# Routed slots of an expert layer: fours of tiles, weight-stationary singles, deeper slot rings

### Which function is being tuned?

```python
x = x + xattn(layernorm(x), ctx_768, ...)          # x: 4 x 1024 x 256, fp32
xf = layernorm(x).reshape(T, D)                    # T = 4096 tokens, D = 256
w, idx = top_k(softmax(xf @ gate_w.T), 2)          # E = 8 experts
w = w / sum(w)
routed = sum_e comb[t, e] * ((silu(xf @ eg[e].T) * (xf @ eu[e].T)) @ ed[e].T)   # H = 512
x = x + swiglu_shared(xf) + routed
```

### What does the change do?

Slots come as nine units of four tiles (two consecutive pair slots each, 18 pair slots) with three or four singles between them (35 singles); the number of steps stays 71. The second half of a four does not wait for the scatters of the first half. A single multiplies with the weights stationary, so that its hidden rows come out transposed: the transposes on TensorE and the ScalarE copy of their result go. The buffers of gathered rows, transposed rows and results become rings of their own (pairs and singles: 4 and 4, 2 and 4, 3 and 4; all were 2 and 2), the result has four PSUM banks in place of three, and GpSimd issues the scatter of slot n-2 ahead of the gather of slot n+3. Both transposes of a pair wait for both gathers. The diff, cut:

```diff
-    NBIG = (TOP * T - E * (2 * P - 1) + 2 * P - 1) // (2 * P)
+    NBIG = 2 * ((TOP * T - E * (4 * P - 1) + 4 * P - 1) // (4 * P))
...
-    NBUF = 6
+    X_RING, T_RING, Y_RING = (4, 4), (2, 4), (3, 4)
...
-        big = [0 < n < NSL - 1 and n * NBIG // (NSL - 2) > (n - 1) * NBIG // (NSL - 2) for n in range(NSL)]
+        units = NSL - NBIG // 2
+        big = []
+        for i in range(units):
+            fours = 0 < i < units - 1 and i * NBIG // (units - 2) // 2 > (i - 1) * NBIG // (units - 2) // 2
+            big += [True, True] if fours else [False]
...
+        def in_ring(n, ring):
+
+            q = rank_of[n] % ring[not big[n]]
+            return (2 * q, 2 * q + 1) if big[n] else (2 * ring[0] + q,)
...
+        def second_half(n):
+
+            return big[n] and rank_of[n] % 2 == 1
...
             for n in range(NSL):
-                for r in buffers(n):
-                    sp.wait_ge(x_got[r], 16 * (uses(n) + 1))
-                    if rank_of[n] >= 2:
-                        sp.wait_ge(sp_up, last_step[same_kind(n, 2)] + 1)
-                    sp.dma_start_transpose(xgt[:, r], gathered(r)[:, 0:C].bitcast(F16)).then_inc(xt_got[r], 16)
...
+                if rounds(n, T_RING):
+                    sp.wait_ge(sp_up, last_step[used_before(n, T_RING)] + 1)
+                sp.wait_ge(ring_sem(x_got, n, X_RING), ring_count(n, X_RING))
+                for t in range(1 + big[n]):
+                    sp.dma_start_transpose(xgt[:, transposed(n).start + t],
+                                           gathered(n)[:, t, 0:C].bitcast(F16)).then_inc(ring_sem(xt_got, n, T_RING), 16)
...
             def gather(n):
...
+                if rounds(n, X_RING):
+                    o = used_before(n, X_RING)
+                    pool.wait_ge(ring_sem(xt_got, o, T_RING), ring_count(o, T_RING))
+                    pool.wait_ge(sp_w, o + 1)
...
             def scatter(n):
                 pool.wait_ge(sp_y, n + 1)
...
-                    for r in buffers(n - 1):
-                        pool.wait_ge(y_out[r], 16 * (uses(n - 1) + 1))
...
+                    if not second_half(n):
+                        for o in range(n - 2 if second_half(n - 1) else n - 1, n):
+                            pool.wait_ge(ring_sem(y_out, o, Y_RING), ring_count(o, Y_RING))
...
             for n in range(NSL):
+                if n >= 2:
+                    scatter(n - 2)
                 if n + AHEAD < NSL:
                     gather(n + AHEAD)
-                if n >= 2:
-                    scatter(n - 2)
...
             def slot_step(k):
...
-                if k >= 1 and not is_big(k - 1):
-                    m = rank_of[steps[k - 1][0]]
-                    act.wait_ge(sp_used, k)
-                    if m >= 2:
-                        act.wait_ge(sp_down, m - 1)
-                    act.copy(ht[:, m % 2], bank[4][:, :].bitcast(F16).rearrange(
-                        "p (s f t) -> p s f t", s=2, f=FC)).then_inc(sp_ht_copied, 1)
...
             def up_small(k, e):
-                r = buffers(steps[k][0])[0]
+                at = transposed(steps[k][0]).start
                 for m in range(2):
-                    for i, (a, c) in enumerate(THREE):
-                        for hf in range(HF):
-                            ins = mm(bank[2 * m + k % 2][:, :], xgt[:, r, c * HF + hf],
-                                     w_rt[:, bass.ds(e, 1), m, a, bass.ts(hf, F)].squeeze(1),
-                                     i == 0 and hf == 0, i == 2 and hf == HF - 1)
+                    for f in range(FC):
+                        for i, (a, c) in enumerate(THREE):
+                            for hf in range(HF):
+                                ins = mm(bank[2 * m + k % 2][:, bass.ts(f, P)],
+                                         w_rt[:, bass.ds(e, 1), m, a, hf * F + f * P:hf * F + f * P + P].squeeze(1),
+                                         xgt[:, at, c * HF + hf], f == 0 and i == 0 and hf == 0,
+                                         i == 2 and hf == HF - 1)
...
             def down_small(k, e):
...
-                pe.wait_ge(sp_ht_copied, m + 1)
-                for i, (a, c) in enumerate(THREE):
-                    for f in range(FC):
-                        ins = mm(bank[5 + n % 3][:, 0:C], ht[:, m % 2, c, f],
+                pe.wait_ge(sp_hl, k + 1)
+                for f in range(FC):
+                    for i, (a, c) in enumerate(THREE):
+                        ins = mm(bank[4 + n % 4][:, 0:C], h_sp[:, k % 3, c, bass.ts(f, P)],
                                  w_rt[:, bass.ds(e, 1), 2, a, bass.ts(f, C)].squeeze(1),
...
-            def transpose_h(k):
...
-                if 1 <= k <= NK and not is_big(k - 1):
-                    transpose_h(k - 1)
```

More of the change, by code:

```diff
@@ L59, in build @@
     XB = 4
-    NBUF = 6
+    X_RING, T_RING, Y_RING = (4, 4), (2, 4), (3, 4)
+    NXT, NY = (2 * a + b for a, b in (T_RING, Y_RING))
     PB = 3
@@ L99, in build @@
         slot_1h = sb("slot_1h", [P, NSL, E], F32)
-        pick_w = sb("pick_w", [P, NBUF, E], F32)
-        lane_w = sb("lane_w", [P, NBUF], F32)
+        pick_w = sb("pick_w", [P, NY, E], F32)
+        lane_w = sb("lane_w", [P, NY], F32)
         stage_w = w_stage[:, :, :].rearrange("p a n -> p (a n)")
[L104 to L109, removed]
+        xg_first = qx[:, 1, 0, 0:6 * 2 * RW].bitcast(F32).rearrange("p (r n) -> p r n", r=6)
+        xg_more = qx[:, 1, 1, 0:6 * 2 * RW].bitcast(F32).rearrange("p (r n) -> p r n", r=6)
+        xgt = qx[:, 0, 1, 0:NXT * 2 * C].rearrange("p (r k t) -> p r k t", r=NXT, k=2 * HF)
+        y_sb = stage_w[:, 0:NY * C].rearrange("p (r c) -> p r c", r=NY)
+        h_sp = stage_w[:, NY * C:NY * C + 3 * F].bitcast(F16).rearrange("p (r s n) -> p r s n", r=3, s=2)
         rows_d = nc.dram_tensor("rows_d", (T, RW), F32, kind="Internal").ap()
@@ L228, in build @@
         base_e = sb("base_e", [P, E], F32)
-        pairs_e = sb("pairs_e", [P, E], F32)
+        fours_e = sb("fours_e", [P, E], F32)
         big_end = sb("big_end", [P, E], F32)
@@ L343, in build @@
         x2c_ready = sem("x2c_ready")
-        x_got = [sem(f"x_got{i}") for i in range(NBUF)]
-        y_out = [sem(f"y_out{i}") for i in range(NBUF)]
-        xt_got = [sem(f"xt_got{i}") for i in range(NBUF)]
+        x_got = [sem(f"x_got{i}") for i in range(sum(X_RING))]
+        y_out = [sem(f"y_out{i}") for i in range(sum(Y_RING))]
+        xt_got = [sem(f"xt_got{i}") for i in range(sum(T_RING))]
         sp_up = sem("sp_up")
@@ L352, in build @@
         sp_used = sem("sp_used")
-        sp_ht_copied = sem("sp_ht_copied")
-        sp_down = sem("sp_down")
         sp_y = sem("sp_y")
@@ L415, in build, with ring_sem, ring_count, rounds @@
         last_step = [first_step[n] + (1 if big[n] else 0) for n in range(NSL)]
[L417 to L424, removed]
+        def in_ring(n, ring):
+            q = rank_of[n] % ring[not big[n]]
+            return (2 * q, 2 * q + 1) if big[n] else (2 * ring[0] + q,)
+        def ring_sem(sems, n, ring):
+            return sems[rank_of[n] % ring[not big[n]] + (0 if big[n] else ring[0])]
+        def ring_count(n, ring, more=1):
+            return 16 * (1 + big[n]) * (rounds(n, ring) + more)
+        def second_half(n):
+            return big[n] and rank_of[n] % 2 == 1
+        def rounds(n, ring):
+            return rank_of[n] // ring[not big[n]]
+        def used_before(n, ring):
+            return next(o for o in range(NSL) if big[o] == big[n] and rank_of[o] == rank_of[n] - ring[not big[n]])
+        def gathered(n):
+            r = in_ring(n, X_RING)
+            if big[n]:
+                return (xg_first if r[0] < 4 else xg_more)[:, r[0] % 4:r[0] % 4 + 2]
+            q = r[0] - 2 * X_RING[0]
+            return (xg_first, xg_more)[q % 2][:, 4 + q // 2:5 + q // 2]
+        def transposed(n):
+            r = in_ring(n, T_RING)
+            return slice(r[0], r[-1] + 1)
         def columns(n):
             return (2 * rank_of[n], 2 * rank_of[n] + 1) if big[n] else (2 * NBIG + rank_of[n],)
[L430 to L440, removed]
         GATE_STEP = (4, 4, 6, 7, 8, 9, 10, 12)
@@ L580, in _ @@
             for n in range(NSL):
-                for r in buffers(n):
-                    sp.wait_ge(x_got[r], 16 * (uses(n) + 1))
-                    if rank_of[n] >= 2:
-                        sp.wait_ge(sp_up, last_step[same_kind(n, 2)] + 1)
-                    sp.dma_start_transpose(xgt[:, r], gathered(r)[:, 0:C].bitcast(F16)).then_inc(xt_got[r], 16)
-            for r in range(NBUF):
-                sp.wait_ge(y_out[r], 16 * sum(r in buffers(n) for n in range(NSL)))
+                if transposed(n).stop > NGB and not rounds(n, T_RING):
+                    sp.wait_ge(gu_ready, FS)
+                if rounds(n, T_RING):
[4 more added lines that the diff above has]
+                                           gathered(n)[:, t, 0:C].bitcast(F16)).then_inc(ring_sem(xt_got, n, T_RING), 16)
+            for n in range(NSL):
```

(69 more changed lines are left out.)

### What does the profiler show before the change?

The page is one execution under the profiler, slowest core; times in us unless marked ns, Lnnn a source line. Parts: engine busy times, 40 slices in busy tenths (PEclk is TensorE's granted clock), DMA queues, the critical chain, the costliest instruction groups (busy, mean ns, idle before and its releaser), DMA issues.

```text
span 656.2 us, 15449 instructions
## 1 busy us (share of the span) xinstructions
PE 577.4 (88%) x5212; PEld 406.2 (62%) x5212; DVE 415.5 (63%) x926; ACT 343.8 (52%) x572; POOL 396.4 (60%) x335
## 2 busy tenths in 40 slices
PE   3698777998779989897979999999999999999990
PEld 1243335776656555454546787888787787878860
DVE  5997985999868645999854454544445454445440
ACT  3987777988789845653444333343333333333420
POOL 5689999999852044232355536657566756667442
PEclk9898886999899999998999999999999999999996
DMA  8447301263347799853576546667556666657522
GB/s 257 108 70 172 65 1 26 50 141 48 50 101 216 181 240 260 216 130 102 137 124 108 90 81 99 100 91 109 88 98 105 95 105 90 108 89 106 92 33 33
DMA packets 121102, 72.44 MB, mean 110 GB/s; under 512 B 91779, under 2 KB 114246, under 8 KB 121030
## 3 DMA queue, kind: packets, MB, share of 16 engines
q1 hardware_dynamic: 101974, 44.01, 30.2%
q0 software_dynamic: 19056, 27.43, 26.0%
HBM read 29.47 MB, written 22.15 MB: 79 GB/s over the span
## 4 chain that ended last, share of the span: by engine, by line
PE 51%; DVE 18%; POOL 7%; ACT 7%; issue 5%; SPq 5%; DMA 5%; POOLq 0%; ACTq 0%; DVEq 0%
PE bank L1556 50%; DVE bank L1146 4%; SPq L555 3%; DMA out<-w_stage,map_i 3%; DVE hidden L1446 2%; DVE bank L1454 2%; PE bank L1923 1%; POOL arena L745 1%; POOL qx L656 1%; ACT arena L840 1%; POOL arena L663 1%; POOL arena L649 1%; POOL w_sh L681 1%; DVE arena L1193 1%; ACT arena L945 1%
## 5 line engine op out<-in xcount | busy, mean ns | idle before, releaser
L1556 PE MATMUL bank<-qx,arena 128*128 128x256 f16 (+1 forms) x1584 | 154.0, 276 | 3.5 <-ACT hidden L920 1.9
L769 POOL DMA_INDIRECT out<-w_stage,map_i x71 | 113.8, 1604 | 69.6 <-DMA out<-w_stage,map_i 35.9
L1556 PE MATMUL bank<-arena 128*128 128x34 f16 (+5 forms) x1282 | 118.1, 235 | 28.4 <-DMA arena<-in_bk 7.4
L1556 PEld LDWEIGHTS bank<-qx,arena 128*128 (+1 forms) x1584 | 124.9, 98 | 22.3 <-issue 7.9
L1525 DVE TENSOR_TENSOR hidden<-bank,hidden 128x512 f32<-128x512 f32 x71 | 49.1, 692 | 107.1 <-ACT hidden L1043 105.3
L1556 PEld LDWEIGHTS bank<-arena 128*128 128x128 f16 (+1 forms) x1282 | 73.7, 102 | 62.1 <-issue 25.6
L756 POOL DMA_INDIRECT qx<-rows_d,map_i x71 | 74.5, 1050 | 58.7 <-DVE lane_w L1517 36.4
L1043 ACT ACTIVATE hidden<-bank 128x512 f32<-128x512 f32 x71 | 42.4, 598 | 124.6 <-PE bank L1556 124.6
L1556 PE MATMUL bank<-arena,w_stage 128*128 x852 | 104.7, 273 | 1.3 <-ACT w_stage L1049 1.2
L1556 PE MATMUL bank<-qx,w_sh 128*128 128x512 f16 x384 | 90.2, 382 | 5.0 <-DVE hidden L1446 2.9
L1556 PEld LDWEIGHTS bank<-arena,w_stage 128*128 128x128 f16 x852 | 81.7, 98 | 18.8 <-issue 4.7
(11 more groups left out here) (193 smaller groups left out, 702.5 us busy)
## 6 DMA issues: line engine op xcount, KB each, us to landing
w_stage<-in_w_all SPq DMA_DIRECT2D x27, 512.0 KB, 3.8
out<-x_sb POOLq DMA_DIRECT2D x16, 512.0 KB, 7.0
x_sb<-in_x SPq DMA_DIRECT2D x8, 512.0 KB, 7.5
rows_d<-arena SPq DMA_DIRECT2D x8, 512.0 KB, 3.8
qx<-rows_d,map_i POOLq DMA_INDIRECT x71, 2.9
qx<-qx SPq DMA_TRANSPOSE x71, 3.2
out<-w_stage,map_i POOLq DMA_INDIRECT x71, 3.9
arena<-arena SPq DMA_TRANSPOSE x56, 2.5
```

The source lines that it names most:

```text
L769: pool.indirect_dma_start(out=out, out_offset=bass.IndirectOffsetOnAxis(ap=map_i[:, 1, i:i + 1], axis=0), in_=y_sb[:, r], in_offset=None, ...
L1556: return pe.matmul(o, a, b, start=first, stop=last, skip_group_check=not check)
```

### What were the times without the change?

| what | us |
|---|---|
| time, median of 3 runs (655.48 to 657.88) | 656.54 |
| the profiled execution, its own time | 657.94 |
| its span in the trace | 656.2 |
| TensorE busy | 577.4 (88%) |
| VectorE, ScalarE, GpSimd busy | 415.5, 343.8, 396.4 |
| last matmuls of the routed stage begin | 638.21 |
| they end | 639.74 |

### What happened to the run time?

Slower: a run takes 15.9% more time than it did.

| | before | after |
|---|---|---|
| time, median us | 656.83 (655.48 to 657.88) | 761.74 (757.76 to 763.84) |
| ratio | | 1.1591, 95% interval 1.1536 to 1.1647 |
| span of the profiled execution, us | 656.2 | 761.2 |
| TensorE busy, us | 577.4 | 638.7 |
| last matmul ends, us | 639.74 | 748.50 |

What follows compares the result with a forecast made beforehand. TensorE's matmuls were taken to bound the routed stage. From 656.5 us, 4 us less of matmuls, 21 us more of stalls for late gathers and 3 us less at the end gave 670 us, range 649 to 686.

Steps and rivals of the forecast that it cites:

- TensorE paces the stage: Routed stage: TensorE sets the pace, the chain of waits staying on its matmuls from 370 to 623 us.
- A single takes 4.0 us: Weight-stationary single: 48 matmuls of 128 columns plus twelve of 256, 2.7 + 1.3 = 4.0 us, against 4.2 before.
- The 56 ns: Single's 128-column matmuls: 56 ns apiece, from eight passes with their own weights that took 0.45 us.
- A step of a pair stays at 4.0 us: Pair steps on TensorE: 4.0 us each, with 36 of them in place of 50.
- Gathers come late, five stalls of 3.5 us, 21 us in all: GpSimd's queue, gather behind scatter: 15.6 against 12 us, five gaps 18 us, other gaps and opening run perhaps 3 us.
- The 5.0 us: Gather on GpSimd: time from its issue to its transposed tile, 616.29 to 621.33 us.
- 3 us less at the end: Scatters behind the last matmul, 16.4 us before: fours save one landing, perhaps 3 us.
- The way to the other side, 647 us: Gathers still arrive in time; 4 us of matmuls and 5 us of tail are saved: 647 us; faster 0.25.

### Why was the prediction wrong?

The main cause of the 105 us is the weight-stationary single. Its weight tiles are addressed through a register that holds the expert, and each different tile needs a register instruction in TensorE's queue, 32 for 48 matmuls. Matmuls of 256 columns (one every 109 ns) hide them, matmuls of 128 columns (one every 56 ns with fixed addresses) do not and come every 86 ns. With the gather put back ahead of the scatter the kernel took 742.4 us; with the addresses fixed as well, 670.8 us: 72 us for the addresses alone. Taken step by step, the kernel with fours and rings alone (the old singles, the gather first) took 665.8 us (+9 over 656.8 of before), with the weight-stationary singles 742.4 (+77), with the scatter first as well 761.7 (+19). The two large parts overlap, because slow singles give the gathers time, so their shares hang on the order: with the scatter first and the old singles the kernel took 714.8 us (+49 over 665.8), and the weight-stationary singles then add 47.

- **TensorE paces the stage: right.** Apart from 18 us in which it waited for transposed rows, its own matmuls and its own instruction stream set the time.
- **A single takes 4.0 us (48 x 56 ns and twelve of 256 columns): wrong, and this is the step that failed.** It took 6.2 us. The 48 took 4.26 us from the first start to the last end, where they take 2.84 us with fixed addresses. The rest, 0.8 us, stands at their end: the expert of the down projection is loaded into its register only when the last of the 48 has started (the load starts at 492.4 us, the first down matmul at 493.25), while in the kernel before a pair's load started 1.6 us ahead of the down projection (512.6 against 514.2). 35 x 2.2 = 77 us. The 56 ns came from eight transposes in a row, whose addresses are fixed; the prediction did not ask whether the new matmuls have fixed addresses too. With the addresses of the 48 fixed and nothing else altered, the step took 3.99 us, as the sum had it.
- **A step of a pair stays at 4.0 us: wrong by a little.** In most fours of the changed kernel the first two steps took 4.5 to 4.9 us and the last two 4.0 to 4.4. Only where the first step ran at the lower clock (5.3 to 5.6 us) did the other three take 3.9 to 4.0. TensorE loads the expert twice a step (0.30 us a load, 0.15 us of register work behind it), and in the slow steps this is no longer hidden behind the matmuls: with fixed addresses and the gather first, in a step of 4.9 us the load for the down projection started 1.1 us ahead of it and took 0.68 us, and a gap of 0.28 us followed; with fixed addresses and the scatter first, in a step of 3.9 us, it started 1.9 us ahead. That this is the whole of the excess was not tested by a run of its own.
- **Gathers come late, five stalls of 3.5 us, 21 us in all: the mechanism and the places were right, the size by luck.** The changed kernel waited 18.3 us for transposed rows, 16.6 of them in five waits before the five fours that follow four singles, and putting the gather first took 19 us off. But two errors cancelled. One such wait, counted from the start of the second of the four singles (535.00 us): the scatter starts 7.5 us later (5.5 were counted), two scatters and the first gather take 5.2 us (5.1), and from the second gather to the first matmul on its tile pass 9.2 us (5.0). That is 21.9 us, against 19.6 us of TensorE's work (12): a wait of 2.3 us. The parts of that last stretch, for a pair's second gather in the kernel with fixed addresses: it started at 516.37 us and landed 2.9 us later, its transpose stood 1.3 us behind the pair's first and landed 3.7 us after its own start, and TensorE went on at 525.21, 8.8 us after the gather. The 5.0 us came from the gather of a single, and the end of the transpose's entry in its queue (1.2 us) was taken for the arrival of the tile. With the old singles (4.35 us) the same order cost 49 us (714.8 against 665.8 us): waits of up to 7.6 us before a four. Behind most of these waits the first step of the four ran at half clock, which was not in the sum; in the changed kernel four such steps took some 1.5 us more each.
- **3 us less at the end: right.** 12.7 us of scatters behind the last matmul in place of 16.5.
- **The way to the other side, 647 us, was not there.** With both causes taken away the kernel still took 670.8 us with weight-stationary singles and 665.8 us with the old ones.

What stays open is what the fours and rings themselves cost: 9 us with the old singles, 14 us with fast weight-stationary ones. By rows, with the old singles: 14 more singles at 4.35 in place of steps of pairs at 4.03 us are 4.5 us; 36 steps of pairs at 4.19 in place of 4.03 us are 6 us; at the start of the stage TensorE waits 2.8 us for the rows of the fourth single and then multiplies at the lower clock, which makes the steps there 4.6 us longer; and the shorter end gives 6 us back. That is 9 us. It is a sum, not a run.

### What carries over to other kernels?

When an operand's address comes from a register, count the instructions that set it, not only the matmuls: about 45 ns for each of them here, free beside a matmul of 256 columns and a third of the pace beside one of 128. A duration borrowed from another group of instructions holds only if that group is fed in the same way. And in an in-order queue that both fetches and stores, a fetch put behind a store that waits for the result loses its head start; measure the fetch from its issue to the first use of the data, not to the end of the queue's entry.

### What did the runs show of the hardware?

- Among matmuls of 128 columns a register instruction that sets a weight address cost TensorE (4.26 - 2.84) / 32 = 44 ns, about the 46 ns that it is recorded with.
- 128-column matmuls with a weight load of their own and fixed addresses ran 56 ns apart, 48 in a row.
- In the kernel with fixed addresses in the singles, after a wait of 6.95 us TensorE's granted clock was 0.51 from 526 to 530 us, the lower of its two levels (1.2 GHz), and 24 matmuls took 5.07 us instead of 2.78. Stretches of this kernel (us; busy us and count of PE, PEld, DVE, ACT, POOL; clock; DMA share; GB/s):

```profile
513.00:522.00 9.00, 4.92 (x67) 4.20 (x65) 4.26 (x10) 1.92 (x4) 7.25 (x6) 1.00 0.60 100
522.00:526.00 4.00, 0.79 (x4) 0.63 (x5) 0.00 (x0) 0.00 (x0) 2.60 (x2) 0.63 0.62 110
526.00:530.00 4.00, 4.00 (x21) 2.84 (x19) 0.00 (x0) 0.00 (x0) 0.00 (x0) 0.51 1.15 121
```

- In the changed kernel 24 such matmuls took 4.2 to 4.5 us behind four of the five waits of 2.3 to 4.3 us (granted clock 0.50 from 558 to 560 us), and 2.81 us, at full clock, behind the fifth, of 3.21 us. Two of the four in TensorE's timeline:

```profile
427.89 4.29 PE L1569 MATMUL bank<-qx,arena 128*128 128x256 f16 x24 [4.27 <-DMA qx<-qx]
556.92 4.47 PE L1569 MATMUL bank<-qx,arena 128*128 128x256 f16 x24 [2.29 <-DMA qx<-qx]
```
